# Order of the attention copy and the third exponential on ScalarE, in a fused cross-attention and feed-forward kernel

## The diff under test

In every slot from 1 to 30, ScalarE now copies the attention of unit u-1 first and takes the third exponential of unit u+1 behind it. The three slots that had this order keep it, slot 0 is unchanged, and so is every instruction's work.

```diff
                 if u == 0:
                     keep_values(2, 0, 2)
-
                 rows_slot = fb >= 0 and p == TT_SLOT
-                if more and u > 0 and not rows_slot:
-                    exp_tile(u + 1, 2)
                 if more and u > 0:
                     keep_attn(u - 1)
-                if more and rows_slot:
                     exp_tile(u + 1, 2)
                 if u + 2 < UNITS:
                     keep_q_hi(u + 2, q_bank(u + 2))
```

## The computation

```python
# x: 4 x 256 x 128, context: 4 x 512 x 96, 16 heads of 64
xn  = layernorm(x)
q, k, v = xn @ Wq, context @ Wk, context @ Wv        # split into 16 heads
sim  = einsum('bhid,bhjd->bhij', q, k) * 64 ** -0.5
attn = softmax(sim, axis=-1)
out  = einsum('bhij,bhjd->bhid', attn, v)            # heads joined again
x = x + out @ Wo + bo
t = layernorm(x)
x = x + layernorm_affine(t + relu(t @ w1 + b1) @ w2 + b2)
```

## Where the time went without the edit

| what | value |
|---|---|
| median of 3 runs | 249.14 us (248.67 to 249.38) |
| profiled execution, time | 249.06 us |
| profiled execution, span | 247.3 us |
| TensorE matmuls busy | 238.2 us, 96% |
| VectorE busy | 186.9 us, 76% |
| ScalarE busy | 193.1 us, 78% |
| GpSimd busy | 182.8 us, 74% |
| TensorE's granted clock | full in all 40 slices |

### One profiled run, no edit

One profiled execution on the slowest core, in us unless ns is written; L12 is line 12 of the kernel. 1 busy time (PEld: TensorE's weight loads), 2 busy tenths in 40 slices (PEclk: granted clock), 3 DMA queues, 4 the chain that ended last, 5 costly groups with the idle time before them and its releaser, 6 DMA issues.

```text
span 247.3 us, 6521 instructions
## 1 busy us (share of the span) xinstructions
PE 238.2 (96%) x2506; PEld 177.6 (72%) x2506; DVE 186.9 (76%) x471; ACT 193.1 (78%) x481; POOL 182.8 (74%) x226
## 2 busy tenths in 40 slices
PE   7889999999999999999999999999999999999983
PEld 2365777777777787777777877777777877778872
DVE  1598788888888868677888669787788678866545
ACT  3789988888999668988799668998699668986521
POOL 1858899999969677988589675955588774945863
PEclk9999999999999999999999999999999999999999
DMA  6970100040000010000002000000000000000000
GB/s 163 269 205 3 24 3 0 3 97 3 0 3 3 12 25 0 3 0 3 0 3 48 8 3 3 3 0 3 0 3 4 21 3 1 1 3 3 3 21 21
DMA packets 6142, 5.98 MB, mean 24 GB/s; under 512 B 640, under 2 KB 4736, under 8 KB 6112
## 3 DMA queue, kind: packets, MB, share of 16 engines
q1 hardware_dynamic: 5440, 4.26, 6.7%
q0 software_dynamic: 560, 1.11, 2.1%
q10 hardware_dynamic: 112, 0.20, 0.4%
HBM read 3.93 MB, written 0.52 MB: 18 GB/s over the span
## 4 chain that ended last, share of the span: by engine, by line
PE 88%; DVE 5%; DMA 2%; POOL 2%; ACT 1%; issue 1%; POOLq 0%; DVEq 0%
PE pv_bank L851 23%; PE score_bank L821 17%; PE ptr_lo L838 12%; PE score_bank L859 4%; PE score_bank L755 4%; PE proj_bank L804 2%; PE pv_bank L797 2%; PE proj_bank L793 2%; PE proj_bank L792 2%; PE pv_bank L798 2%; DMA x_sb<-in_x 2%; PE ptr_hi L838 2%; PE score_bank L874 2%; DVE negmax L602 1%; PE score_bank L882 1%; PE score_bank L756 1%
## 5 line engine op out<-in xcount | busy, mean ns | idle before, releaser
L303 POOL TENSOR_TENSOR probs<-probs,rden 128x512 f32<-128x512 f32 x125 | 127.7, 1042 | 45.4 <-DVE rden L607 41.7
L458 ACT ACTIVATE probs<-score_bank,negmax 128x512 f32<-128x512 f32 x128 | 88.0, 688 | 9.7 <-DVE negmax L602 5.0
L602 DVE TENSOR_REDUCE negmax<-score_bank 128x1 f32<-128x512 f32 x128 | 84.5, 681 | 6.1 <-PE score_bank L821 5.9
L851 PE MATMUL pv_bank<-probsT,values 128*64 128x256 f32 x496 | 60.3, 385 | 0.0
L464 ACT ACTIVATE probsT<-ptr_lo 128x512 f32<-128x512 f32 x63 | 37.4, 594 | 23.8 <-PE ptr_lo L838 23.3
L617 DVE COPY probsT<-ptr_hi 128x512 f32<-128x512 f32 x63 | 43.0, 682 | 15.8 <-PE ptr_hi L838 15.8
L838 PEld LDWEIGHTS ptr_lo<-ident,probs 64*128 64x128 f32 x504 | 38.2, 139 | 16.8 <-issue 12.5
L851 PEld LDWEIGHTS pv_bank<-probsT,values 128*64 128x64 f32 x496 | 32.9, 136 | 15.5
L838 PE MATMUL ptr_lo<-ident,probs 64*128 64x64 f32 x504 | 42.8, 225 | 1.2 <-ACT values L454 0.6
L838 PE MATMUL ptr_hi<-ident,probs 64*128 64x64 f32 x504 | 43.0, 225 | 0.0
L838 PEld LDWEIGHTS ptr_hi<-ident,probs 64*128 64x128 f32 x504 | 38.2, 139 | 0.5
(11 more groups left out here) (181 smaller groups left out, 381.1 us busy)
## 6 DMA issues: line engine op xcount, KB each, us to landing
ctx_sb<-in_ctxT SPq DMA_DIRECT2D x1, 576.0 KB, 8.7
wq_sb<-in_Wq SPq DMA_DIRECT2D x2, 256.0 KB, 5.6
wo_sb<-in_Wo SPq DMA_DIRECT2D x1, 512.0 KB, 9.1
w_sb<-in_w SPq DMA_DIRECT2D x2, 256.0 KB, 7.7
wk_sb<-in_Wk SPq DMA_DIRECT2D x2, 192.0 KB, 5.5
wv_sb<-in_Wv SPq DMA_DIRECT2D x2, 192.0 KB, 5.9
x_sb<-in_x SPq DMA_DIRECT2D x1, 384.0 KB, 7.2
ctx_hi<-ctx_hi POOLq DMA_DIRECT2D x3, 128.0 KB, 2.6
```

The source lines that it names most:

```text
L303: nc.gpsimd.tensor_tensor(probs[:, u % 2, i, :], probs[:, u % 2, i, :], rden[:, u % 2, i:i + 1].to_broadcast([P, NK]), ALU.mult).then_inc( ...
L458: nc.scalar.activation(probs[:, u % 2, i, :], score_bank[i][:, :], ACT.Exp, bias=negmax[:, u % 2, i:i + 1], accum_out=den[:, u % 2, i:i + ...
L602: nc.vector.tensor_reduce(negmax[:, u % 2, i:i + 1], score_bank[i][:, :], AX_X, ALU.max, negate=True).then_inc(maxed, 1)
L851: ins = nc.tensor.matmul(pv_bank[cols(h, DH), 0:NQ], values[:, kt, c:c + DH], probsT[:, u % 2, h, kt, :], start=(kt == 0), stop=(kt == KT ...
```

## A guess before measuring

TensorE was taken to bound the steady part, with 88% of the chain of waits. The sum was 249.14 + 0.15 (last slot) plus some 0.05 (odd slots): 249.3 us, 8 times in 10 between 248.7 and 250.4.

## Measured

New time over old: 1.0021, so close to no change.

The changed kernel takes 249.78 us (median of 9 runs, 249.26 to 250.07) against 249.05 us (median of 9, 248.67 to 249.38) for the kernel before, measured beside it. The ratio is 1.0021 with a 95% interval of 1.0012 to 1.0030: slower by 0.52 us, between 0.30 and 0.75. The two medians themselves lie 0.73 us apart, near the upper end of that interval.

What follows compares the result with a forecast made beforehand.

Steps and rivals of the forecast that it cites:

- The bank's readiness: Slots already in the new order: bank ready for the copy 1.99 us after the product's start; third exponential 0.28 us behind the copy.
- The fourth exponential: Ordinary slot: starts 1.51 us after the copy, so near 61.30 us at most, against 60.80 before the change.
- TensorE loses nothing in most slots: In most of the 27 slots that change, TensorE was expected to lose no time.
- The reason given: Steady part: TensorE carries 88% of the chain of waits, and no matmul in it waits on ScalarE for long.
- The last slot: Its normalisations lead into the tail; the later third exponential pushes the pair at 230.02 us, and the end, by about 0.15 us.
- some 0.05 for odd slots: Small term in the sum, some 0.05 us, added for odd slots beside the last slot's 0.15 us.
- perhaps 0.1 to 0.2 us late: GpSimd's normalisations, 1.05 us each, still fed in order, with the third one late by this much.
- The strongest way to slower: Fourth exponential, 0.2 us late, delays the next slot's first copy in some ten ordinary slots: adds 2 us, giving 251.3 us.
- Nothing gained: The value piece behind the copy of the attention doesn't wait for that copy, so the earlier copy saves no time.

## Afterwards

### Why the prediction was right in the main and short on the size

The prediction said 249.3 us, within 248.7 and 250.4, most likely no change beyond 0.3%. Measured were 249.78 us and a ratio of 1.0021 (1.0012 to 1.0030): within 0.3%, and clear of zero on the slower side. The forecast loss was 0.15 to 0.2 us, the measured one 0.52 us.

- **The main cause.** Behind the copy of the attention, the third exponential has to wait until TensorE has finished the product with the values. Its sum, VectorE's reciprocal and GpSimd's normalisation come late with it (the fourth exponential's too), and this costs where GpSimd has no slack ahead of TensorE's transposes: 0.21 us in slots 6 and 7 (12.40 us against 12.19) and 0.20 us in the last slot (from its first copy to the end 22.34 to 22.42 us in the four kernels with the new order there, 22.14 to 22.23 in the three without it; with half of GpSimd's bias addition moved out of slot 7, 0.20 of the 0.21 us were gone under the same order on ScalarE). That is 0.41 us of the measured 0.52 (0.30 to 0.75). With the order of before put back in slots 1 to 7 and 30 alone, and the new order kept in the other 19 changed slots, the kernel took 0.9995 of the time before (0.9984 to 1.0006). The remaining 0.1 us (0.3 by the medians, which lie 0.73 us apart) was not traced to a cause; the code ahead of the first slot, which the change doesn't touch, varied by 0.84 us between seven traces.
- **The bank's readiness.** The prediction took the start of the copy from the slots that already had the new order: 1.99 us behind the product's start, with the third exponential 0.28 us behind the copy. Measured in an ordinary slot: 2.00 and 0.28 us. Right.
- **The fourth exponential** was bounded at 0.5 us late and put at 0.2 in an ordinary slot. Measured 0.21 us (3.21 us behind the product's start, 3.00 before). Right, but for slot 5, where ScalarE also copies the transposed x: there it came 0.38 us late (5.30 us behind the slot's first copy, 4.92 before).
- **TensorE loses nothing in most slots.** Right for slots 8 to 29: the kernel with only these changed took the time of before (ratio 0.9995). The reason given, that no matmul waits on ScalarE for long, doesn't stand in the chain's shares that it names; the page's idle times bear it out (TensorE's transposes idled 1.2 us in all, 0.6 of it for ScalarE).
- **The last slot** was put at 0.15 us, by its third and fourth normalisations, which lead into the tail. The normalisations started 5.15 us behind the slot's first copy, against 4.95: the mechanism was right, and the size is 0.20 us.
- **The term that was mis-sized is "some 0.05 for odd slots", all that the sum had for the slots ahead of the last.** It measured 0.21 us. GpSimd's delay was seen, as "perhaps 0.1 to 0.2 us late", and that was right (the third normalisation of slot 6 started 44.51 us behind slot 0's first copy, 44.31 before), but GpSimd's slack was not looked up by slot. In slots 4 to 7 of the kernel before, GpSimd already goes from one piece to the next (lines below): normalisations from 58.75 us, the bias addition at 62.91 (2.38 us), the next normalisations at 65.24, the second of them done at about 67.29, and TensorE's transposes at 67.44. A gap that opens in the normalisations of slots 5 or 6 is carried through there, and the transposes of slot 7 waited 0.16 us for GpSimd in the changed kernel. With half of the bias addition moved to slot 10, these two slots took 12.20 us under the new order. With slot 5 alone put back, slot 6 opened a gap of 0.33 us and the loss stayed (66.15 us from slot 0 to slot 10, 65.93 before), so putting this one slot back didn't help.
- **The strongest way to slower** was that the late fourth exponential delays the next slot's first copy in some ten slots, 2 us in all. It didn't happen: slots 10 to 30 took 142.58 us against 142.54. ScalarE had the slack: its wait for TensorE ahead of a slot's first copy shrank by some 0.2 us (from 2.12 to 1.89 us at slot 10, from 0.51 to 0.26 at slot 13), and at six slots (9, 16, 17, 24, 25 and 29) the 0.32 to 0.47 us of before don't show in the timeline any more. Little is left at those six for a further delay.
- **Nothing gained:** the value piece behind the copy started 0.24 us after the matmul ahead of it (60.94 less 60.70), the pace of the matmul ahead of it (60.70 less 60.47). Right.

The kernel before, GpSimd in slots 6 and 7, then TensorE's transposes of slot 7:

```profile
58.75 4.20 POOL L303 TENSOR_TENSOR probs<-probs,rden 128x512 f32<-128x512 f32 x4
62.91 2.38 POOL L318 TENSOR_TENSOR xbo<-x_sb,rows 128x1024 f32<-128x1024 f32 x1
65.24 4.05 POOL L303 TENSOR_TENSOR probs<-probs,rden 128x512 f32<-128x512 f32 x4
```

```profile
67.44 0.24 PE L838 MATMUL ptr_lo<-ident,probs 64*128 64x64 f32 x1
```

### What to carry to other kernels

An engine that is busy for 74% of the span, as GpSimd here, can have stretches without any slack: before an operation on its chain is made later, read that engine's timeline slot by slot and look for the last place where it idles ahead of the consumer. A wait on the bounding engine's newest product, put ahead of work that feeds that engine again, can close a loop: with the third exponential a further step back in seven slots, behind the high part of q as well, the loss up to slot 10 went from 0.2 to 1.9 us. And with effects of 0.1 to 0.2%, cut the traces at landmarks of the same kernel stage; the start alone moved by more than the whole effect.

### What the runs showed of the hardware

The stretch ahead of the first slot is the noisiest part of this kernel: slot 0's first copy came at 16.11 to 16.95 us in seven traces, while its code was the same. Part of it is TensorE's warm-up matmuls, which began at 1.45 us in all seven and spanned 4.63 to 5.49 us. From the timelines of the kernel with slot 30 alone changed, and of the changed kernel:

```profile
1.45 4.63 PE L889 MATMUL score_bank<-ones 128*128 128x512 f32 x6 [1.45 <-DVE ones L649]
```

```profile
1.45 5.49 PE L885 MATMUL score_bank<-ones 128*128 128x512 f32 x6 [1.45 <-DVE ones L645]
```

| kernel | rise of the clock, us | warm-up matmuls, us | slot 0's first copy, us |
|---|---|---|---|
| new order in slot 30 alone | 5.09 | 4.63 | 16.19 |
| new order, bias addition halved | 5.55 | 4.86 | 16.11 |
| before | 5.86 | 5.02 | 16.60 |
| new order in all slots but 5 | 6.49 | 5.32 | 16.58 |
| third exponential later still in slots 1 to 7 | 6.81 | 5.49 | 16.74 |
| changed | 7.20 | 5.49 | 16.95 |
| order of before in slots 1 to 7 and 30 | 7.21 | 5.49 | 16.94 |

The sixth warm-up matmul took 1.06 us in the changed kernel, where it ended ahead of the rise, and 0.59 us in the kernel before, where it started behind it. In the first four rows the warm-up grows by half of what the rise comes later (0.69 us for 1.40), as it would if the clock were at its lower level (1.2 GHz) until then. So the two profiles of before and changed start 0.35 us apart with the rise some 1.3 us apart; the rise varies among kernels whose code is the same here, and is no effect of the change. That it also explains the remaining difference of the medians is not shown, as only one trace of each kernel was kept.

The Trainium skill, page "TensorE: Matmul & The Clock Gate", section "Part 1: The HAM clock gate", says that the number of slow matmuls at a kernel's start changes from run to run of the same kernel. The traces agree, with the sixth matmul starting 0.85 us behind the fifth in five of them, 0.69 and 0.46 us in the two in which the clock rose first.
